# A two-layer graph kernel on one core: which mirrored blocks are turned by DMA, and the order of masks and second-layer items

## The diff under test

Moved blocks are now three steps from their host and so every third block is moved. The change of `k + 4` into `k + 3` in `moved_pairs` makes 17 moved blocks (8, 11, 14, 17, 21, 24, 27, 30, 33, 36, 39, 42, 45, 48, 51, 55, 58) out of 13, and 39 normal ones out of 43. On VectorE `mask_moved` goes behind the second `low_part` of its step: every host has a step before it with something in `FAR_AT` to attend, so the branch ahead of the first `low_part` is never taken. `transpose_blocks` goes to the end of the step. On TensorE the second-layer items of a step go behind `attend_far` and `turns`, ahead of the `attend_near` of a step that has an `attend_far`; where a moved block that is no host has a normal one after it, `attend_near` goes behind `turns`. In the late part two pieces of `first_group` are cut in two around `h2_products`.

```diff
@@ vector, attention(): step k
+                    if k + 1 in GUEST and FAR_AT[k] is None:
+                        mask_moved(GUEST[k + 1])
                     if k + 2 < NP:
                         ...
                         low_part(k + 2, 0)
                     if FAR_AT[k] is not None:
                         spill(FAR_AT[k])
                     if k + 1 in NORMAL:
                         mask_far(k + 1)
-                    if k + 1 in GUEST:
-                        mask_moved(GUEST[k + 1])
                     if k + 2 < NP:
                         low_part(k + 2, 1)
-                    if k + 2 in MOVED:
-                        transpose_blocks(k + 2)
+                    if k + 1 in GUEST and FAR_AT[k] is not None:
+                        mask_moved(GUEST[k + 1])
                     ...
                         if after in (1, 2):
                             second_rows(g, after - 1)
+                    if k + 2 in MOVED:
+                        transpose_blocks(k + 2)
@@ tensor: step k
                 if k + 2 < NP:
                     scores(k + 2)
+                if k == NP - 1:
+                    pe.wait_ge(s_far, len(NORMAL))
+                    first_group([2], 0, 16)
+                if FAR_AT[k] is not None:
+                    attend_far(FAR_AT[k])
+                elif k + 1 not in NORMAL or k not in MOVED:
+                    attend_near(k)
+                if k % 2 == 0 and 3 <= k // 2 + 2 < NS:
+                    unit_transpose(k // 2 + 2)
+                if k + 1 in NORMAL:
+                    turns(k + 1)
                 for g in range(EARLY):
                     after = k - (FIRST[g + 1] + 8)
                     if after == 0:
                         h2_transposes(g)
                     if after in (1, 2):
                         h2_products(g, after - 1)
-                if k == NP - 1:
-                    pe.wait_ge(s_far, len(NORMAL))
-                    first_group([2], 0, 16)
-                if FAR_AT[k] is not None:
-                    attend_far(FAR_AT[k])
-                else:
-                    attend_near(k)
-                if k % 2 == 0 and 3 <= k // 2 + 2 < NS:
-                    unit_transpose(k // 2 + 2)
-                if k + 1 in NORMAL:
-                    turns(k + 1)
-                if FAR_AT[k] is not None:
+                if FAR_AT[k] is not None or k in MOVED and k + 1 in NORMAL:
                     attend_near(k)
@@ tensor: after the last step
             h2_transposes(5)
-            first_group([3], 0, 16)
+            first_group([3], 0, 8)
             h2_products(5, 0)
             h2_products(5, 1)
+            first_group([3], 8, 16)
             h2_transposes(6)
             first_group(ALL, 16, 20)
             h2_transposes(7)
             h2_products(6, 0)
+            first_group(ALL, 20, 22)
             h2_products(6, 1)
-            first_group(ALL, 20, 24)
+            first_group(ALL, 22, 24)
@@ moved_pairs()
-        at = k + 4
+        at = k + 3
```

## The computation

```python
h = jnp.maximum(_layernorm(x), 0.0)
norm2 = jnp.linalg.norm(h, axis=1, keepdims=True)
cos = beta[0] * (h @ h.T) / (norm2 @ norm2.T + 1e-07)
P = jax.nn.softmax(cos + (1.0 - adj) * -1e9, axis=1)
x = x + P @ h
h = jnp.maximum(_layernorm(x), 0.0)
deg = jnp.clip(jnp.sum(adj, axis=1, keepdims=True), 1.0)
return x + h @ W_self + (adj @ h / deg) @ W_neigh
```

## Baseline

| | |
|---|---|
| median of 3 runs | 488.49 us (488.49 to 489.3) |
| profiled execution, its own time | 487.26 us |
| its span | 485.4 us |
| TensorE matmul (PE) busy | 456.6 us, 94% |
| VectorE (DVE) busy | 293.6 us, 60% |
| ScalarE (ACT) busy | 288.2 us, 59% |
| GpSimd (POOL) busy | 257.3 us, 53% |
| chain that ended last | PE 80%, DVE 9%, ACT 5%, issue 3% |
| granted TensorE clock | 1.0 in all slices |
| PE busy from 60 to 360 us | 292.4 of 300 us |
| PE busy from 360 to 390 us | 28.4 of 30 us |
| PE busy from 390 to 485 us | 92.3 of 95 us |
| DMA share from 240 to 270 us | 1.00 |

### Its profile

How to read it: one execution, slowest core, us unless ns; L and a number is a source line. 1 busy time by engine, 2 the same in 40 slices (tenths; PEclk the granted TensorE clock), 3 DMA queues, 4 the chain that set the end, 5 groups by cost and what they waited for, 6 DMA issues and landing times.

```text
span 485.4 us, 12207 instructions
## 1 busy us (share of the span) xinstructions
PE 456.6 (94%) x5096; PEld 378.9 (78%) x5096; DVE 293.6 (60%) x685; ACT 288.2 (59%) x437; POOL 257.3 (53%) x249
## 2 busy tenths in 40 slices
PE   1869998999999999998999999999998999999997
PEld 1747887788787887886788777877787888888886
DVE  6966656777776776767857777776865321122232
ACT  2999897767977768965798769767854000000000
POOL 3889786757956578764797558666552000000000
PEclk9999999999999999999999999999999999999999
DMA  8167877988899698997599688855500000000000
GB/s 246 27 68 152 173 167 182 213 148 163 163 227 220 138 197 159 238 206 186 106 202 229 125 168 197 185 74 92 77 3 2 3 23 22 23 23 23 23 23 22
DMA packets 45899, 59.68 MB, mean 123 GB/s; under 512 B 3600, under 2 KB 38672, under 8 KB 45840
## 3 DMA queue, kind: packets, MB, share of 16 engines
q1 hardware_dynamic: 35472, 49.42, 33.5%
q0 software_dynamic: 10368, 9.44, 24.5%
HBM read 78.25 MB, written 8.91 MB: 180 GB/s over the span
## 4 chain that ended last, share of the span: by engine, by line
PE 80%; DVE 9%; ACT 5%; issue 3%; POOL 2%; DMA 1%; SPq 0%; ACTq 0%; DVEq 0%; POOLq 0%
PE ps L1182 22%; PE ps L1056 15%; PE ps L1067 8%; PE ps L1165 6%; PE ps L1137 5%; PE ps L1162 5%; PE ps L1164 5%; PE ps L1140 5%; PE ps L1139 5%; ACT word L600 2%; DVE far L866 2%; ACT ps L601 2%; DVE word L834 1%; DVE adj_t L689 1%; DMA x_sb<-in_x_dram 1%
## 5 line engine op out<-in xcount | busy, mean ns | idle before, releaser
L453 POOL TENSOR_TENSOR near<-word,adj_t 128x1024 f32<-128x1024 f32 x72 | 145.0, 2014 | 91.9 <-DVE word L834 88.9
L600 ACT ACTIVATE word<-ps,small 128x512 f16<-128x512 f32 x144 | 136.6, 949 | 66.7 <-PE ps L1056 65.1
L834 DVE TENSOR_TENSOR word<-ps,word 128x512 f16<-128x512 f32 x144 | 106.1, 737 | 76.0 <-ACT ps L601 75.8
L1182 PE MATMUL ps<-table,adj_t 128*128 128x257 f16 x1024 | 114.6, 274 | 0.0
L1056 PE MATMUL ps<-unit_t 128*128 128x512 f16 x432 | 107.5, 379 | 5.7 <-DVE word L834 3.8
L1182 PEld LDWEIGHTS ps<-table,adj_t 128*128 128x128 fp8e4 x1024 | 100.0, 98 | 13.5
L601 ACT ACTIVATE ps<-ps,small 128x512 f32<-128x512 f32 x144 | 108.7, 755 | 0.0
L1162 PE MATMUL ps<-table,near 128*128 128x129 f16 x576 | 102.6, 219 | 1.7 <-POOL near L453 1.5
L1165 PE MATMUL ps<-table,near 128*128 128x129 f16 x576 | 102.9, 222 | 0.0
L1164 PE MATMUL ps<-table,near 128*128 128x128 f16 x576 | 102.6, 219 | 0.0
L1137 PE MATMUL ps<-table,far 128*128 128x129 f16 x448 | 79.9, 219 | 1.6 <-DVE far L866 1.1
(11 more groups left out here) (88 smaller groups left out, 470.3 us busy)
## 6 DMA issues: line engine op xcount, KB each, us to landing
stage<-in_adj_dram SPq DMA_DIRECT2D x56, 512.0 KB, 5.4
adj_t<-in_adj_dram POOLq DMA_DIRECT2D x72, 128.0 KB, 4.9
turned_blocks<-packed SPq DMA_DIRECT2D x13, 512.0 KB, 4.6
moved_words<-turned_blocks SPq DMA_DIRECT2D x52, 128.0 KB, 4.2
x_sb<-in_x_dram SPq DMA_DIRECT2D x4, 512.0 KB, 6.1
x_again<-in_x_dram SPq DMA_DIRECT2D x7, 256.0 KB, 5.9
out_dram<-x_sb SPq DMA_DIRECT2D x7, 256.0 KB, 2.3
far<-in_x_dram SPq DMA_DIRECT2D x1, 256.0 KB, 5.1
```

The source lines that it names most:

```text
L453: pool.tensor_tensor(ring(near, k), ring(word, k), adj_t[:, near_adj(k)], ALU.mult).then_inc(s_near, 1)
L600: act.activation(half(word16, k, c, 0, HIGH, TPS), score(k, c), ACT.Exp, bias=exp_bias, scale=exp_scale)
L834: dve.tensor_tensor(half(word16, k, c, 0, LOW, TPS), score(k, c), half(word16, k, c, 0, HIGH, TPS), ALU.subtract).then_inc(s_elo, 1)
L1182: return pe.matmul(ps[:, agg_bank(g, t), 0:TW], adj_t[:, at:at + P], tab(b), start=(b == 0), stop=(b == T - 1))
```

## Timing with the edit

About level: a run takes 0.38% less time than it did.

| | before | after |
|---|---|---|
| median, 20 runs each on one chip | 488.42 us | 486.14 us |
| ratio | | 0.9962, 95% interval 0.9946 to 0.9978 |
| profiled execution, its own time | 487.26 us | 485.39 us |
| its span | 485.4 us | 483.6 us |
| TensorE matmul (PE) busy / not busy | 456.6 / 28.8 us | 451.9 / 31.7 us |

The kernel is 0.4% faster, and the time is 0.3 us from the forecast. "Not busy" is the span less the busy time. TensorE lost 4.7 us of busy time and gained 2.9 us of idle time, so less than half of the work that went away shows in the span.

A forecast was written before the change was run, and what follows sets the result against it. The prediction took TensorE to bound the kernel where the change acts. Its terms summed as 488.5 - 4.2 - 2 + 4 - 1 = 485.3 us, rounded up to 485.8 us, with a range of 481.5 to 491.

The forecast's parts named there:

- The four turnings less: On TensorE, the transposes of four more blocks go away; at 1.04 us each this saves 4.2 us, counting in full.
- The mask behind the second low half: On VectorE, putting the mask last gives back about 2 us of score waits but adds 4 us of mask waits.
- Second-layer items and late pieces: Moving the items and parting the late pieces takes perhaps 1 us of the 2.2 us products waited for table rows.
- The fetch: On the DMA queues, a fetch of moved words that starts one step later still lands in time; no cost.
- The rival: In host steps, later masks cost 17 hosts 10 us, scores return little: about 493 us; chance of slower by over 0.2%: 0.27.

## Looking back

### Why the time came out as forecast, by another route

The measured 486.14 us lies 0.3 us from the forecast 485.8 us and inside its range of 481.5 to 491. That the number is so near is luck: the mechanism of the gain was forecast wrongly, and large errors in three terms cancel. Below, a normal block is one whose words TensorE turns, a moved block one whose words go by DMA, and a host is the later step in which the far matmuls (`attend_far`) take the moved words.

**Main cause.** The gain is the order of instructions on TensorE, above all that of the second-layer items behind `attend_far` and the word transposes. Right behind the scores the items waited for low halves and table rows of VectorE (4.5 us of idle time in all); behind the far matmuls and the turnings most of these were ready (1.6 us). TensorE's new order alone, put into the kernel before, gives a ratio of 0.9886 (0.9866 to 0.9906); together with the block transposes' new place on VectorE 0.9870, 5.7 us by the medians. With the items (and the block transposes) put back in the changed kernel, the time rises by 0.75%, 3.7 us, to 489.93 us, above the kernel before. The rest of TensorE's order is one near block that now stands behind the turnings, at step 8: in the traces it gives 1.0 of the 4.5 us. No run has that part alone. The other parts of the change take most of it back: the mask behind the second low half costs 0.75% (3.7 us) with every third block moved and 0.7% with every fourth, and the third-block rule costs 0.5% alone and about 0.2% in the other two pairs, whose intervals overlap. Parting the late pieces gives 0.8 us of the final stage in the traces.

**The four turnings less (forecast: 4.2 us that count in full).** Their size was right: TensorE's busy time for them fell from 44.7 to 40.6 us. That they count was wrong. This is the first step that failed. With every third block moved and nothing else changed the kernel took 490.81 us against 488.49 us: TensorE's idle time grew by 4.5 us, 2.2 us of it before far matmuls that wait for a mask of moved words. With the new orders in place, 17 moved blocks against 13 took 3.0 us off TensorE's busy time and added 3.8 us of idle time (486.14 against 485.0 us). The likely reason, argued from the program and these waits and not tested by itself: a turning is work that TensorE has at hand in a step before a normal block; in a step before a moved block it has none, so the step ends 1.0 us sooner while VectorE has as much to do, and what TensorE needs from VectorE comes too late. The forecast named this ("unless another engine keeps TensorE waiting in its place") and let it pass because VectorE is busy for only 60% of the span. An average says nothing of the single steps in which TensorE and VectorE meet.

**The mask behind the second low half (forecast: 2 us back from the scores, 4 us more waiting for masks, a net cost of 2 us).** The direction was right and the size by the medians too small. TensorE's idle time before the far matmuls behind such a mask grew from 1.1 to 6.8 us. With the mask between `spill` (VectorE's adding up of what `attend_far` made) and the second low half again and all else as changed it is 3.0 us, and the kernel takes 482.9 us: the place costs 3.7 us by the ratios, after what the scores give back (1.5 us of idle time). By the two traces it costs 2.4 us, near the forecast's 2 us. The place holds for 15 of the 17 hosts; for two the mask stands ahead of both low halves. The forecast had the mask end 1 us later. In the step at 125 us it ended 1.57 us later, for it also ran into GpSimd's conversion of adjacency words and lasted 2.08 us, where most last 1.21.

**Second-layer items and late pieces (forecast: 1 us together).** This term was mis-sized most: the items' order gave 3.7 us and the late pieces 0.8 us in the traces. The forecast took only the 2.2 us in which products waited for table rows as its stake. With TensorE's order alone the products' idle time fell from 3.1 to 0.9 us, that of their transposes from 1.4 to 0.7 us, that of scores for low halves from 3.8 to 2.3 us, and the scores' busy time fell by 0.9 us for the same 432 matmuls, which is best read as short stalls counted as busy. Of the 1.5 us before scores 1.1 us are the near block's at step 8, which the forecast had no term for. The weight loads of scores waited 14.4 us for low halves, and the forecast put part of that down to the mask's place; with TensorE's order alone it fell to 9.6 us with the mask where it was (1.05 us of that at step 8, 1.79 to 0.74).

**The fetch (forecast: still lands in time).** Held: in the changed kernel no mask of moved words waited for its DMA. With the mask between `spill` and the second low half, two did, for 1.1 us in all.

**The rival.** The forecast's way to the other side, later masks costing 10 us and little coming back from the scores, was near in kind: the mask's place and the third blocks together cost 0.9%, about 4.4 us (481.66 us with both undone). What kept the kernel faster was TensorE's order, which the forecast and its rival both weighed at 1 us or less.

### What to carry to other kernels

When a change has several parts, price each from the step in which it acts, down to a part that acts in one or two steps, and treat an order of instructions on the busiest engine as a term of its own: items that wait for another engine belong behind work that waits for nothing. Work taken off the busiest engine counts only if the next thing it does there is ready that much sooner. A wait is no spare room: filling it with the near block, which put off work that feeds another engine, made this kernel 0.9% slower, about 1.7 us of it by a stretch of half clock behind a longer wait.

### What the runs showed of the hardware

VectorE's mask of moved words (two inputs in SBUF, 1.21 us by itself) and GpSimd's instructions don't overlap freely; one stands while the other ends. In the changed kernel the mask was issued at 125.79 us, just behind a GpSimd conversion that ran from 125.75 to 126.80, and ended at 127.87: 1.07 us after that conversion, close to its own length. GpSimd's near mask, issued at 126.77, lasted 2.98 us where the median is 2.02 us; VectorE's mask was still running for the first 1.10 us of it. In the whole trace of the changed kernel 15 near masks last over 2.1 us (2.59 to 3.00 us), one for each mask of moved words that stands behind the low half, and each of them has 0.71 to 1.12 us in common with that mask. The low half releases GpSimd's near mask at the moment at which VectorE goes on to its own. The mean of all 72 near masks is 2189 ns, 157.6 us in all. With the mask of moved words ahead of the second low half they took at most 2096 ns (2013 on average, 144.9 us in all). TensorE did not pay for it: its idle time before near matmuls that wait for GpSimd is 1.5 us in either kernel. VectorE's masks out of PSUM (L845) kept their 1.22 us in every kernel.

The Trainium skill, page "SBUF — State Buffer", section "SBUF: two separate sides", says that the pair of ports that VectorE and GpSimd share is an exclusive lock, held for the whole instruction, which a VectorE operation with two SBUF inputs takes against a GpSimd operation that reads SBUF. The trace agrees: the near mask lasted 0.96 us longer than the median when VectorE's mask was still running for its first 1.10 us.

TensorE's granted clock was 1.00 in all stretches of the kernel before. With the near block put first in host steps it was 0.51 (1.2 GHz) from 236.6 to 240.1 us, after TensorE had been busy for only 3.4 of the 6 us from 230 to 236 us, and matmuls that take 0.22 us elsewhere took 0.31 us there.
